# Expert results weighted and added by indexed transfers into two sums in memory, in place of gathers

**Trace summary.** How to read it: one execution, slowest core, us unless ns; L and a number is a source line. 1 busy time by engine, 2 the same in 40 slices (tenths; PEclk the granted TensorE clock), 3 DMA queues, 4 the chain that set the end, 5 groups by cost and what they waited for, 6 DMA issues and landing times.

```text
span 1546.4 us, 38389 instructions
## 1 busy us (share of the span) xinstructions
PE 1345.2 (87%) x9266; PEld 1227.0 (79%) x9267; DVE 850.0 (55%) x3412; ACT 910.3 (59%) x2383; POOL 721.0 (47%) x868
## 2 busy tenths in 40 slices
PE   4856888788988889999999999999789888988886
PEld 4845778777887879898989898989778787877776
DVE  6972444444544434444444444433457776777777
ACT  2414565555655666666666666666456565656654
POOL 7725666656666602223232223100466666666661
PEclk9977999989888889999999999999979999999998
DMA  7144343432222216677776767655233222332321
GB/s 223 52 191 153 129 168 129 166 122 92 92 85 88 82 36 205 213 217 223 221 212 214 220 204 221 202 160 164 84 96 88 86 86 87 88 93 87 88 88 41
DMA packets 151276, 212.47 MB, mean 137 GB/s; under 512 B 20929, under 2 KB 126146, under 8 KB 150210
## 3 DMA queue, kind: packets, MB, share of 16 engines
q1 hardware_dynamic: 117442, 114.41, 23.6%
q0 software_dynamic: 33792, 97.56, 19.8%
HBM read 111.24 MB, written 100.66 MB: 137 GB/s over the span
## 4 chain that ended last, share of the span: by engine, by line
PE 68%; DVE 10%; another core or an unknown queue 8%; issue 7%; ACT 4%; SPq 2%; DVEq 1%; ACTq 0%; DMA 0%
PE psS L960 20%; PE psS L833 9%; PE psT L847 5%; PE psT L944 5%; PE psO L969 4%; PE psM L969 4%; PE psV L820 2%; PE psQ L780 2%; PE psV L791 2%; DVE x_all L1588 2%; PE psQ L801 1%; PE psT L861 1%; ACT pr L1126 1%; PE psT L860 1%
## 5 line engine op out<-in xcount | busy, mean ns | idle before, releaser
L658 POOL DMA_INDIRECT shared_mem<-slot_outs,idx_st x256 | 270.7, 1057 | 148.8 <-issue 57.5
L960 PEld LDWEIGHTS psS<-sm,wt 128*128 128x128 f32 x2560 | 299.4, 192 | 41.2 <-ACT sm L1220 37.7
L599 POOL DMA_INDIRECT slot_rows<-x_out_st,idx_st x256 | 260.4, 1017 | 150.8 <-issue 64.7
L960 PE MATMUL psS<-sm,wt 128*128 128x128 f32 x2560 | 325.7, 281 | 3.6 <-ACT sm L1220 1.4
L1134 ACT COPY prT<-psT 128x384 f32<-128x384 f32 x256 | 122.2, 477 | 233.1 <-remote 148.0
L833 PE MATMUL psS<-kT,qz 128*128 128x192 f32 x1024 | 244.0, 363 | 16.0 <-DVE qz L1480 8.3
L1235 ACT COPY wt<-shared_mem 128x512 f32 x320 | 197.9, 618 | 100.8 <-issue 98.5
L1126 ACT ACTIVATE pr<-sm,nmax 128x192 f32<-128x192 f32 x512 | 205.1, 449 | 42.1 <-issue 22.5
L847 PE MATMUL psT<-ident,pr 128*128 128x128 f32 x768 | 142.0, 298 | 89.0 <-ACT prT L1134 78.2
L1537 DVE CUSTOM_DVE_ANT_0 sm<-psS,pr 128x192 f32<-128x192 f32 x512 | 162.0, 354 | 65.6 <-issue 64.9
L833 PEld LDWEIGHTS psS<-kT,qz 128*128 128x128 f32 x1024 | 179.1, 206 | 23.3 <-issue 17.9
(11 more groups left out here) (266 smaller groups left out, 2467.7 us busy)
## 6 DMA issues: line engine op xcount, KB each, us to landing
pr<-slot_rows SPq DMA_DIRECT2D x160, 256.0 KB, 3.1
slot_outs<-sm SPq DMA_DIRECT2D x160, 256.0 KB, 2.4
slot_rows<-wt SPq DMA_DIRECT2D x16, 512.0 KB
shared_mem<-in_L_ffn_We_gate POOLq DMA_DIRECT2D x56, 128.0 KB, 3.6
shared_mem<-in_L_ffn_We_up POOLq DMA_DIRECT2D x56, 128.0 KB, 3.8
shared_mem<-in_L_ffn_We_down POOLq DMA_DIRECT2D x56, 128.0 KB, 3.8
x_all<-in_L_attn_x SPq DMA_DIRECT2D x4, 1024.0 KB, 9.7
xn_tiles<-sm SPq DMA_DIRECT2D x32, 128.0 KB, 1.8
```

The source lines that it names most:

```text
L599: pool.indirect_dma_start(slot_rows, bass.IndirectOffsetOnAxis(ap=idx_st[:, j, k:k + 1], axis=0), x_out_st[:, j % 2, :], None).then_inc(sc ...
L658: pool.indirect_dma_start(rows_in[:, j, k, :], None, slot_outs, bass.IndirectOffsetOnAxis(ap=idx_st[:, j, k:k + 1], axis=0)).then_inc(rows ...
L960: last = mm(psS[:, j % 2, (2 * a + n) * P:(2 * a + n + 1) * P], wt[j % 2][:, a, c, n * F:(n + 1) * F], xsT[:, j % 2, a, c, :], start=(c == ...
```

**Starting point.**

- time of the profiled execution: 1547.94 us, span 1546.4 us, mean granted TensorE clock 0.926
- busy: TensorE / VectorE / ScalarE / GpSimd: 1345.2 / 850.0 / 910.3 / 721.0 us
- first and last store of a pair's result (160 stores): 578.8 and 1091.5 us
- 256 gathers: 270.7 us of GpSimd, first 1096.1, last 1520.5 us
- 256 weighted adds: 123.3 us of VectorE, first 1123.4, last 1540.8 us
- masked score halves on VectorE, 300 to 420 us: 66 (16 belong to one block)
- stores of results by SyncE: 160 of 256 KB, 2.4 us from issue to landing

**Reference program.**

```python
tidx, tw = _gate(x, gate_w, gate_bias)          # 8 experts a token, weights sum to 2.5
w_dense = jnp.zeros((T, E)).at[jnp.arange(T)[:, None], tidx].add(tw)
def body(acc, ws):
    wg, wu, wdn, cw = ws
    hmid = jax.nn.silu(x @ wg) * (x @ wu)
    return (acc + cw[:, None] * (hmid @ wdn), None)
y, _ = jax.lax.scan(body, jnp.zeros_like(x), (We_gate, We_up, We_down, w_dense.T))
...
x = x + attention(xn) + (y + shared(xn))
```

**Modification.** Each row that is scattered to a slot carries 17 more words: the token's eight slots, its eight weights and its place in the sums (rows of 288 words in place of 256). The weights are picked and scaled by VectorE in the first attention half, one block ahead of the scatter. In the expert stage VectorE finds each row's own weight and token from these words, and multiplies the result by the weight as it takes it out of PSUM. GpSimd adds the two tiles of a pair by indexed, adding transfers into two sums in memory, tile 0 into the first and tile 1 into the second; each add waits until the add before it into the same sum has landed. Unused slots go to a spare row for each partition. In the second half SyncE loads both sums by plain transfers, and VectorE adds them: two adds a block of tokens in place of eight. SyncE now issues the loads of the experts' weights, and ScalarE those of the pairs. SyncE also clears the sums, and the buffer of results lies in the memory of `qz`.

```diff
-XS, YS = 4, 2
+XS, YS = 4, 4
+SUMS = 2
+ROW = 288
@@ SyncE, scatter staging
+                if j == 0:
+                    sp.wait_ge(meta_ready, i + 1)
+                at = meta[:, bass.ds(2 * i + j, 1), :].rearrange("p a n -> p (a n)")
+                    sp.dma_start(x_out_st[:, j, D:D + META], at).then_inc(scatter_in[j], 16)
@@ SyncE, behind the expert stage
+            sp.wait_ge(pairs_done, PAIRS + 1)
+            for b in range(SUMS):
+                sp.wait_ge(added[b], 16 * PAIRS)
+            def load_sums(j, t):
+                for b in range(SUMS):
+                    at = sums[b][0:T, :].rearrange("(t p) d -> t p d", p=P)[t]
+                    sp.dma_start(sums_in[:, j, b, :], at).then_inc(sums_ready[j], 16)
@@ GpSimd (load_expert, announce, gather, announce_rows removed)
+            def add_rows(j, u):
+                pool.wait_ge(y_kept, u + 1)
+                pool.sem_inc(blocks_begun, 1)
+                for a in range(2):
+                    b = a
+                    if not (isinstance(u, int) and u == 0):
+                        pool.wait_ge(added[b], 16 * u)
+                        pool.sem_inc(blocks_begun, 1)
+                    pool.indirect_dma_start(sums[b], bass.IndirectOffsetOnAxis(ap=row_idx[:, j, a:a + 1], axis=0),
+                                            ys[:, j, a, :], None, compute_op=ALU.add).then_inc(added[b], 16)
@@ ScalarE, expert stage
+            def load_pair(j, u):
+                act.dma_start(xs[j], slot_pairs[u]).then_inc(xs_in[j], 16)
...
+                if ahead and nth > 0:
+                    act.wait_ge(row_meta, u)
+                    load_pair((j + XS - 1) % XS, u + XS - 1)
@@ VectorE, first attention half
+            def pick_weights(n, t, places):
+                for k in places:
...
+                    v.scalar_tensor_tensor(w_waste[:, n, k, :], flat(sc_t), flat(slot8)[:, k:k + 1], flat(scores_t),
+                                           ALU.is_equal, ALU.mult, accum_out=flat(w8)[:, k:k + 1]).then_inc(picked, 1)
@@ VectorE, expert stage
-            def keep_y(j, u, turn, first):
+            def keep_y(j, u):
                 dve.wait_ge(pairs_done, u + 2)
-                if not first:
-                    dve.wait_ge(y_out[j % YS], 16 * turn)
-                v.tensor_copy(ys[:, j % YS, :, :].rearrange("p a d -> p (a d)"), (psM, psO)[j % 2][:]).then_inc(y_kept, 1)
+                dve.wait_ge(row_meta, u + 1)
+                for a in range(2):
+                    last = v.tensor_scalar(ys[:, j, a, :], (psM, psO)[j % 2][:, a * D:(a + 1) * D], row_w[:, j, a:a + 1], None, ALU.mult)
+                last.then_inc(y_kept, 1)
+            def keep_meta(j, u, recycled):
+                if recycled:
+                    for a in range(2):
+                        dve.wait_ge(added[a], 16 * (u - YS + 1))
+                if not (isinstance(u, int) and u == 0):
+                    dve.wait_ge(row_meta, u)
+                for a in range(2):
+                    v.scalar_tensor_tensor(w_parts[:, a, :], xs[j][:, a, D:D + K], own_slot[:, j % 2, a:a + 1], xs[j][:, a, D + K:D + 2 * K],
+                                           ALU.is_equal, ALU.mult, accum_out=row_w[:, j, a:a + 1])
+                v.tensor_scalar(row_idx[:, j, :], xs[j][:, :, D + 2 * K], row_at[:], float(T + P), ALU.min, ALU.add)
+                v.tensor_scalar(own_slot[:, (j + 1) % 2, :], own_slot[:, j % 2, :], 2.0 * P, None, ALU.add).then_inc(row_meta, 1)
@@ VectorE, second attention half
-                    row = rows_in[:, bass.ds(j, 1), k, :].rearrange("p a d -> p (a d)")
-                    ins = v.scalar_tensor_tensor(x_all[:, t, :], row, w8[:, t, k:k + 1], x_all[:, t, :], ALU.mult, ALU.add)
+                    ins = v.tensor_tensor(x_all[:, t, :], x_all[:, t, :], sums_in[:, j, k, :], ALU.add)
```

More of the change, by code:

```diff
@@ L50 @@
 ROWS = 4
+LANES = 2
 ROUND = 2.0 ** 23
 MANY = 9
-ZROWS = 4
+ZROWS = 2
+SROWS = 3
 TROWS = 8
@@ L112, in build @@
         ra_t, rb_t, scores_t, sc_t = (table(n) for n in (0, 1, 3, 4))
-        assert RING * WE <= 3 * NB * E
+        assert RING * WE <= 3 * NB * E and LANES * SUMS * D <= 3 * NB * E
         ring_gu = shared_mem[:, 0:RING * 2 * D].rearrange("p (r c n) -> p r c n", r=RING, c=DC)
         ring_d = shared_mem[:, RING * 2 * D:RING * WE].rearrange("p (r n) -> p r n", r=RING)
-        rows_in = shared_mem[:, 0:ROWS * K * D].rearrange("p (j k d) -> p j k d", j=ROWS, k=K)
+        sums_in = shared_mem[:, 0:LANES * SUMS * D].rearrange("p (j n d) -> p j n d", j=LANES, n=SUMS)
         gbias = sb("gbias", [P, E])
@@ L121, in build @@
         top8 = sb("top8", [P, NB, K])
-        slot8 = sb("slot8", [P, NB, K])
+        meta = sb("meta", [P, NB, META])
+        slot8, w8 = meta[:, :, 0:K], meta[:, :, K:2 * K]
         slot_idx = sb("slot_idx", [P, NB, K], U32)
-        w8 = sb("w8", [P, NB, K])
-        wsum = sb("wsum", [P, NB])
+        wsum = sb("wsum", [P, 2])
+        row_at = sb("row_at", [P, 1])
+        own_slot = sb("own_slot", [P, 2, 2])
+        row_w = sb("row_w", [P, YS, 2])
+        row_idx = sb("row_idx", [P, YS, 2], U32)
+        w_parts = sb("w_parts", [P, 2, K])
         rkv_rows = table(2).rearrange("p t e -> p (t e)")[:, 0:4 * P].rearrange("p (j n) -> p j n", j=2)
         lat_rows = table(2).rearrange("p t e -> p (t e)")[:, 4 * P:8 * P]
-        tail_zeros = table(2).rearrange("p t e -> p (t e)")[:, 0:TROWS * D]
+        tail_zeros = shared_mem[:, 3 * NB * E - TROWS * ROW:3 * NB * E]
         tail_at = sb("tail_at", [P, EPD])
@@ L188, in build @@
         gate_mul = pr_mem[:, 3 * D:5 * D]
-        xs = pr_mem[:, 0:XS * 2 * D].rearrange("p (j a d) -> p j a d", j=XS, a=2)
-        ys = sm_mem[:, 0:YS * 2 * D].rearrange("p (j a d) -> p j a d", j=YS, a=2)
-        xsT = sm_mem[:, YS * 2 * D:(YS + 2) * 2 * D].rearrange("p (j a c t) -> p j a c t", j=2, a=2, c=DC)
+        xs = [m.rearrange("p (a d) -> p a d", a=2) for m in
+              [pr_mem[:, n * 2 * ROW:(n + 1) * 2 * ROW] for n in range(XS - 1)] + [sm_mem[:, 0:2 * ROW]]]
+        ys = qz[:].rearrange("p c u h t -> p (c u h t)").rearrange("p (j a d) -> p j a d", j=YS, a=2)
+        xsT = sm_mem[:, 4 * D:8 * D].rearrange("p (j a c t) -> p j a c t", j=2, a=2, c=DC)
         sgT, hT = (prT_mem[:, n * 4 * P:(n + 1) * 4 * P].rearrange("p (j a t) -> p j a t", j=2, a=2)
@@ L312, in build @@
         weights_in = [sem(f"weights_in{j}") for j in range(2)]
+        picked = sem("picked")
+        pick_steps = sem("pick_steps")
+        meta_ready = sem("meta_ready")
+        row_meta = sem("row_meta")
+        added = [sem(f"added{n}") for n in range(SUMS)]
+        sums_ready = [sem(f"sums_ready{j}") for j in range(LANES)]
         experts_ready = sem("experts_ready")
@@ L411, in _ @@
                     stage_scatter(j, e + 1, False)
-                for n in range(2):
-                    clear_unused(2 * e + n)
+                for n in range(RING // ZROWS):
+                    clear_unused(RING // ZROWS * e + n)
+                for n in range(e * 11 // RING, (e + 1) * 11 // RING):
+                    clear_sums(n)
                 sp.dma_start(ring_gu[:, e, :, 0:F], rows(A["L0_ffn_We_gate"][e])).then_inc(first_weights, 16)
@@ L435, in store_pair @@
[L435 to L454, removed]
+            sp.wait_ge(first_weights, 48 * RING)
+            sp.sem_inc(experts_ready, RING)
+            def load_expert(j, e):
+                end = sp.value_load(ends_row[0:1, bass.ds(e - RING, 1)], min_val=1, max_val=PAIRS + 1)
+                sp.wait_ge(pairs_done, end)
+                r = e % RING
+                sp.dma_start(ring_gu[:, r, :, 0:F], rows(A["L0_ffn_We_gate"][e])).then_inc(weights_in[j], 16)
+                sp.dma_start(ring_gu[:, r, :, F:2 * F], rows(A["L0_ffn_We_up"][e])).then_inc(weights_in[j], 16)
+                sp.dma_start(ring_d[:, r, :], A["L0_ffn_We_down"][e]).then_inc(weights_in[j], 16)
@@ new lines, in announce @@
+            def announce(j, g):
+                sp.wait_ge(weights_in[j], 48 * (g + 1))
+                sp.sem_inc(experts_ready, 1)
+            for j in range(2):
+                load_expert(j, RING + j)
+            with sp.Fori(1, (E - RING) // 2) as g:
+                for j in range(2):
+                    announce(j, g - 1)
+                    load_expert(j, RING + 2 * g + j)
+            for j in range(2):
+                announce(j, (E - RING) // 2 - 1)
+            sp.wait_ge(pairs_done, PAIRS + 1)
@@ new lines, in _, with store_block @@
+            for b in range(SUMS):
+                sp.wait_ge(added[b], 16 * PAIRS)
+            def load_sums(j, t):
+                for b in range(SUMS):
+                    at = sums[b][0:T, :].rearrange("(t p) d -> t p d", p=P)[t]
+                    sp.dma_start(sums_in[:, j, b, :], at).then_inc(sums_ready[j], 16)
+            def store_block(t):
+                sp.wait_ge(acc_done, t + 1)
+                sp.dma_start(yt[:, t, :], x_all[:, t, :]).then_inc(stored, 16)
+            for j in range(LANES):
```

(129 more changed lines are left out.)

63 lines of the change are left out of this document (20 added, 43 removed).

**Effect.** Slower: a run takes 18.5% more time than it did.

The kernel after the change takes 1835.43 us (median of 10 runs, 1831.9 to 1838.09), the kernel before 1546.6 us (10 runs, 1542.73 to 1556.6): a ratio of 1.1854 between the fast runs, 95% interval 1.1828 to 1.188. By the two medians it is 289 us slower; 1538 us was forecast.

What follows compares the result with a forecast made beforehand. TensorE was taken to pace the expert stage at 3.22 us a pair, with no engine full in the second attention half. 1546 - 18 - 2 + 4 + 10 gave about 1540; predicted 1538 us, range 1512 to 1600.

Steps and rivals of the forecast that it cites:

- A turn of the chain: Expert stage: issue 0.96 us, landing 1.46 and restart 0.4 make 2.8 us a pair, 0.4 under TensorE's 3.22.
- The forecast's way to a slower kernel: Expert stage: an adding transfer lands 1 us later than a plain one, 3.8 us a pair, 93 us added, about 1625 us.
- The loads of the pairs, moved to ScalarE: Expert stage: these eat the pair's slack, with part of reading the old sum; 3.28 us a pair, +10 us.
- The picks of weights in the first half: First attention half: picking weights, 16 a block, costs about +4 us.
- 18 and 2: Second attention half: 15 blocks save 18 us, and the eight last adds behind the last block save 2 us.
- a third of TensorE's idle time: Second attention half: this share of idle time is given back, about 1.2 us a block over 15 blocks, -18 us.

**Why the prediction was wrong.**

The main cause of the 289 us is the chain of adds into each of the two sums. An add may start only when the one before it has landed, and a turn takes about 5.0 us, while TensorE needs 3.2 us a pair: the expert stage (160 pairs of tiles) went from 527.5 to 814.5 us. With four sums in place of two, and the same adds and bytes, it took 608.8 us and the kernel 1633 us: 206 of the 287 us are the wait for landing, and the other 81 come with issuing the transfers (second point below). With adds for the last four pairs only, and all else of the change kept, it took 538.4 us, and a pair 3.26 us by the turnings, as before the change.

- **A turn of the chain (issue, landing, start of the next add into the same sum) was put at 2.8 us, 0.4 under TensorE's 3.22: this failed, and decided the outcome.** The form was right, all three terms were too small. Issue was taken as 0.96 us and is 1.56 us with the add. Landing was taken as 1.46 us, from a scatter in the first attention half; in the expert stage it is 2.8 us in the turn read from the trace, and 2.4 us even for a plain write, in a run whose transfers wrote in place of adding. Waking and starting again was taken as 0.4 us and is 0.8 us. The forecast's way to a slower kernel (landing 1 us later, 3.8 us a pair, 1625 us) was the right mechanism but still too small.
  The Trainium skill (DMA: Bandwidth & Descriptors, Latency and other measured facts) says that the receipt from memory is most of a transfer's fixed cost and grows with the load on HBM. The traces agree, with the core's own DMA traffic for the load: in a run that scattered constant words beside the rows in place of the weights, the load that waited for a scatter of the first half started 1.49 us after its issue in three cases in which 99 GB/s moved, and 2.39 and 2.41 us after it in two in which 290 and 228 GB/s moved. The plain write of the expert stage, 2.4 us, landed while 232 GB/s moved. So the 1.46 us held for a stretch in which little else was under way (90 GB/s).
- **Only the chain was priced, not GpSimd's issue of the transfers beside other engines: a missing term.** With four sums, and so with hardly a wait for landing, the stage still lost 81 us (608.8 against 527.5). There GpSimd issues without a break, 2 x 1.86 = 3.72 us a pair. With plain writes to four sums GpSimd has idle time, yet the stage takes 617.6 us, although less moves than before the change (190 GB/s against 210). There, ScalarE starts on matmuls that ended at 908.12 us only at 912.30, after three indexed transfers.
- **The loads of the pairs, moved to ScalarE, were to eat its slack, with a part of the adds +10 us: not seen.** With adds for the last four pairs only, a pair took 3.26 us, as before. The Trainium skill (DMA: Bandwidth & Descriptors, Issuing engines are not separate DMA queues) says that starting transfers on several engines saves only the sequencer's time for starting them, usually small beside the transfer; the trace agrees, 0.38 us of issue a pair on ScalarE and no change of the pair.
- **The picks of weights in the first half were put at +4 us: near for the picks, but the half became 105.6 us longer.** The wait that comes with them was put at nothing. Each scattered row carries weights that VectorE finishes only at the end of the block before. GpSimd stands still for 148.4 us over the half, waiting for these words, then issues without its pacing, and the other engines slow down: TensorE was busy 11.4 of 23.2 us while 16 scatters went out, and 14.1 of the 14.7 us behind them. With the words taken from a constant and all picks kept, the half took 470.4 us in place of 567.1; the 9 us left over the 461.5 before are the most that the picks can have cost.
- **The second half was to give back 20 us (18 and 2): right direction, size off by five.** It gave back 106.3 us. The forecast saw that VectorE was not the wall, then gave back a third of TensorE's idle time, 1.2 us a block, and put the granted clock at nothing. A block became 6.1 us shorter: 3.6 us are idle time, nearly all there was, and 2.5 us are TensorE's busy time, 23.6 us at clock 0.91 before and 21.1 us at 1.00 after, when TensorE hardly paused. Both came from the gathers: with one gather in eight and every weighted add kept, the kernel before fell from 1556 to 1458 us, with TensorE busy 116.8 of 120 us at clock 1.00. With all gathers at an eighth of the width it took 1557 us, against 1571 for the kernel before beside it.

The sum by stages is +105.6 + 287.0 - 106.3 = +286.3 us, the whole difference of the two spans (286.4).

**What to carry to other kernels.**

A sum in memory that each transfer must update after the last one has landed is a serial loop: price issue, landing and restart in the stage in which it will run, and compare with the time of one step there; more sums share out the wait for landing, but not GpSimd's issue time. Take the landing from a stretch with as much traffic as the stage will have. Indexed transfers issued by GpSimd cost the other engines time here even where nothing waited for their data, so count them per stage as a cost of that stage. Before a transfer is given a new input, look when that input is ready, since work that falls behind its pacing is issued in a burst.

**What was not expected of the hardware.**

While GpSimd issued indexed transfers one after another, the other engines' waits ended late. In the kernel after, at the end of the first half, scatters go out every 1.27 us until 646.4 us. The timeline of TensorE, ScalarE, GpSimd and VectorE there (lines of the four timelines):

```profile
631.31 0.61 PE L798 MATMUL psQ<-xTs,wsu 128*128 128x128 f32 x4
```

```profile
633.53 0.48 ACT L1131 COPY prT<-psT 128x384 f32<-128x384 f32 x1 [3.73 <-remote]
...
637.80 0.28 ACT L1114 ACTIVATE tg<-psQ 128x128 f32<-128x128 f32 x1 [3.10 <-remote]
...
642.05 0.31 ACT L1072 COPY va<-va 128x144 f32<-128x144 f32 x1 [3.77 <-remote]
```

```profile
645.42 0.96 POOL L636 DMA_INDIRECT slot_rows<-x_out_st,idx_st  x1 [0.30 <-issue]
```

```profile
646.93 0.35 DVE L1557 CUSTOM_DVE_ANT_0 sm<-psS,pr 128x192 f32<-128x192 f32 x1 [15.08 <-issue]
```

The tanh on `psQ` (637.80) reads what matmuls wrote that end at 631.92. ScalarE's three waits end about 4.3 us apart (633.53, 637.80, 642.05), and VectorE stands 15.08 us until the last scatter is out. The runs show the size of it where the transfers are spread out: leaving out 14 of the 16 gathers a block in the kernel before made a block of attention 27.4 - 21.6 = 5.8 us shorter, and cutting their bytes to an eighth 0.8 us. By which path GpSimd's issue delays the other engines' waits stays open.

For GpSimd, adding is cheap beside waiting: 0.6 us more issue than a plain write, and about 0.5 us a pair, 5.0 against 4.5, in the chain. For the DMA engines it is not: with four sums they were busy 0.98 of the time at 197 GB/s, and 0.62 at 190 GB/s when the same transfers wrote in place of adding.
